# Layer 1 of a two-layer graph network on Trainium2: padded slots carry a row number past the table, and the gathers are given a bound

### Which function is being tuned?

```python
h = relu(layernorm(x)); x = x + L0(h)           # L0: mean over edges, two 128x128 products, relu
h = relu(layernorm(x)); x = x + L1(h)

def L1(h):                                       # rows = src, cols = dst
    q = (h[rows] @ Wq.T + bq).reshape(-1, 8, 16)
    k = (h[cols] @ Wk.T + bk).reshape(-1, 8, 16)
    v = (h[cols] @ Wv.T + bv).reshape(-1, 8, 16)
    att = einsum('ehd,ehd->eh', q, k) / sqrt(16)
    e = exp(clip(att, -10, 10))
    s = segment_sum(e, rows)
    out = segment_sum((e / (s[rows] + 1e-8))[..., None] * v, rows) + h
    return layernorm(out) * gamma + beta
```

### What was edited?

Pads of the sorted slots are copied from a small table that held 1 to 128 (rows 1 to 128, lane 0). It now holds 8191 everywhere (row 8191, lane 0). The last row of `kv_table` is 6271. The gathers of layer 1 get that row as a bound, and an index above it is skipped, without an error: its partition of `kv` keeps what it had. So that this is a finite number, the ring `kv` is set to zero once, by VectorE in the node phase. `kv` is reserved from the start of the node phase for this, and to make room for it `lane_n` shares its bytes with `n_i` and `r_i`; VectorE, which writes all three, waits for its own writes of them first.

```diff
+    no_row = sbp(sorting, "no_row", [P, P], FP32)
...
-    CONSTS = 12
+    CONSTS = 13
...
-                sp.dma_start(slots_at[BINS * CAPT:BINS * CAPT + P, :], iota1[:, :].bitcast(I32)).then_inc(s_zero, 16)
+                sp.dma_start(slots_at[BINS * CAPT:BINS * CAPT + P, :], no_row[:, :].bitcast(I32)).then_inc(s_zero, 16)
...
+                c_pool.inc(g.memset(no_row[:, :], 8191.0))
...
+    kv = sbp(layer1, "kv", [P, RING1, G, 2 * D], FP32)
...
-        n_i = sbp(phase, "n_i", [P, 4 * P], I32)
-        r_i = sbp(phase, "r_i", [P, 4 * P], I32)
-        lane_n = sbp(phase, "lane_n", [P, TT, P], BF16)
+        nr_i = sbp(phase, "nr_i", [P, 8 * P], I32)
+        n_i, r_i = nr_i[:, 0:4 * P], nr_i[:, 4 * P:8 * P]
+        lane_n = nr_i[:, 0:TT * P // 2].bitcast(BF16).rearrange("p (c s) -> p c s", s=P)
...
+                v.wait_ge(s_di, len(quads))
+                v.wait_ge(s_r1, len(quads))
                 v.tensor_copy(lane_n[:, :, :], n_n).then_inc(s_lane, 1)
                 for k in range(NODE_STEPS + 1):
                     for lag, stage in ((0, update), (1, scale)):
                         if 0 <= k - lag < NODE_STEPS:
                             stage(k - lag)
+                    if k == 3:
+                        c.inc(v.memset(kv[:, :, :, :], 0.0))
...
-        kv = sbp(phase, "kv", [P, RING1, G, 2 * D], FP32)
...
                         g.indirect_dma_start(out=kv[:, r, i, :], out_offset=None, in_=kv_d,
-                                             in_offset=bass.IndirectOffsetOnAxis(dst_i[:, t:t + 1], 0))\
+                                             in_offset=bass.IndirectOffsetOnAxis(dst_i[:, t:t + 1], 0),
+                                             bounds_check=NODE_SLOTS - 1, oob_is_err=False)\
                          .then_inc(s_gk[r], 16)
```

### Where does the old version spend its time?

One profiled execution on the slowest core, in us unless ns is written; L12 is line 12 of the kernel. 1 busy time (PEld: TensorE's weight loads), 2 busy tenths in 40 slices (PEclk: granted clock), 3 DMA queues, 4 the chain that ended last, 5 costly groups with the idle time before them and its releaser, 6 DMA issues. The chain is left out here.

```text
span 4425.2 us, 71751 instructions
## 1 busy us (share of the span) xinstructions
PE 2423.8 (55%) x17659; PEld 2066.2 (47%) x17659; DVE 3022.5 (68%) x8484; ACT 1907.9 (43%) x5540; POOL 3277.5 (74%) x3337
## 2 busy tenths in 40 slices
PE   6655555555555555444456655555555655555553
PEld 4444444444444444433335554555455554555552
DVE  8767667667667667655365777777777777777777
ACT  5343643643653553644554333333333333333334
POOL 4777777777777777777756777777777777777776
PEclk9656666666666666756567778777878778788776
DMA  4332332332332332333444444444444444444443
GB/s 123 92 99 76 103 99 76 104 99 76 104 96 76 105 97 76 104 97 93 98 122 137 133 132 130 132 133 130 132 132 132 131 132 132 132 130 132 133 130 89
DMA packets 258615, 495.79 MB, mean 112 GB/s; under 512 B 73683, under 2 KB 168395, under 8 KB 258220
## 3 DMA queue, kind: packets, MB, share of 16 engines
q0 software_dynamic: 153968, 371.50, 30.5%
q1 hardware_dynamic: 102544, 117.41, 9.4%
q10 hardware_dynamic: 1708, 2.30, 0.2%
HBM read 471.43 MB, written 59.32 MB: 120 GB/s over the span
## 5 line engine op out<-in xcount | busy, mean ns | idle before, releaser
L541 POOL DMA_INDIRECT got<-hk_table,dst x1563 | 1629.0, 1042 | 510.6 <-issue 464.3
L1577 POOL DMA_INDIRECT kv<-kv_table,dst_i x1611 | 1527.8, 948 | 500.5 <-issue 490.9
L1059 PE MATMUL bank<-got,oh 128*128 x2187 | 592.5, 281 | 956.7 <-issue 381.9
L1715 PE MATMUL bank<-qs,ohT 128*128 x3222 | 643.8, 351 | 861.6 <-DVE prod L1597 826.2
L800 DVE TENSOR_TENSOR acc<-acc,bank 128x129 f32 x2187 | 634.9, 290 | 660.0 <-PE bank L1061 221.4
L1715 PEld LDWEIGHTS bank<-qs,ohT 128*128 128x128 f32 x3222 | 537.7, 248 | 969.9 <-issue 701.4
L1059 PEld LDWEIGHTS bank<-got,oh 128*128 128x128 bf16 x2187 | 279.5, 128 | 1074.8 <-issue 873.1
L1163 ACT ACTIVATE away<-iota,negx 128x128 bf16<-128x128 f32 x2187 | 707.3, 386 | 0.0
L1683 ACT ACTIVATE wv_s<-att 128x24 f32<-128x24 f32 x537 | 119.6, 223 | 1267.7 <-DVE wv_s L1618 1209.2
L1169 ACT ACTIVATE oh<-away 128x384 bf16<-128x384 bf16 x733 | 383.2, 523 | 588.4 <-PE bank L1061 547.2
L1725 PE MATMUL bank<-wv_s,oh_f 128*128 128x136 f32 x3222 | 624.6, 345 | 7.2 <-DVE wv_s L1618 7.1
(11 more groups left out here) (240 smaller groups left out, 2954.7 us busy)
## 6 DMA issues: line engine op xcount, KB each, us to landing
lane_r<-lane_of_slot SPq DMA_DIRECT2D x269, 192.0 KB, 3.3
slots_by_bin<-sorted_chunk SPq DMA_DIRECT2D x637, 61.0 KB
kv<-kv_table,dst_i POOLq DMA_INDIRECT x1611, 2.8
got<-hk_table,dst POOLq DMA_INDIRECT x1563
kv_table<-new_kv SPq DMA_DIRECT2D x12, 512.0 KB, 2.9
hk_table<-hk POOLq DMA_DIRECT2D x6, 772.0 KB, 5.3
own_part<-oh SPq DMA_DIRECT2D x24, 128.0 KB, 1.8
out<-o SPq DMA_DIRECT2D x12, 256.0 KB
```

The source lines that it names most:

```text
L541: g.indirect_dma_start(out=got[:, (tile0[k] + t) % RING0, :], out_offset=None, in_=hk_d, in_offset=bass.IndirectOffsetOnAxis(dst0[:, k % 2 ...
L1059: t.matmul(o, w, low, start=True, stop=False)
L1577: g.indirect_dma_start(out=kv[:, r, i, :], out_offset=None, in_=kv_d, in_offset=bass.IndirectOffsetOnAxis(dst_i[:, t:t + 1], 0))\
L1715: ins = t.matmul(bank[1 + u % 3][:, i * D:(i + 1) * D], ohT[:, u % 4, i * P:(i + 1) * P], rows[i], start=True, stop=True)
```

### How fast was the old version?

| what | value |
|---|---|
| median of 3 runs | 4431.17 us (4420.56 to 4431.25) |
| the profiled execution's own time | 4426.95 us |
| its span | 4425.2 us |
| granted TensorE clock, mean | 0.711 |
| GpSimd busy | 3277.5 us, 74% |
| VectorE busy | 3022.5 us, 68% |
| TensorE matmul busy | 2423.8 us, 55% |
| ScalarE busy | 1907.9 us, 43% |
| first and last start of a layer 1 gather | 2348.1 and 4365.8 us |

### What did the forecast say?

The prediction took GpSimd's issue of the layer 1 gathers as the bound, unchanged by skipping; 4431 us plus 5 us for clearing the ring gave 4436 us. It predicted 4437 us, between 4412 and 4525.

### What happened to the run time?

New time over old: 1.0204, so slower.

| | before | after |
|---|---|---|
| median | 4428.23 us (4420.56 to 4431.25, 4 runs) | 4515.62 us (4513.67 to 4516.87, 4 runs) |
| the profiled execution's own time, its span | 4426.95, 4425.2 us | 4516.76, 4515.0 us |
| layer 1 gathers, first and last start | 2348.1, 4365.8 us | 2354.8, 4456.3 us |
| last gather's start to the end of the span | 59.4 us | 58.7 us |

The change made the kernel slower: ratio 1.0204, 95% interval 1.0187 to 1.022, so whether it is 2% or a little less stays open and that it is slower does not. The two profiled executions differ by 89.8 us in span, and the times of the layer 1 gathers cut this into three parts: the first gather starts 6.7 us later, the gather loop is 2101.5 - 2017.7 = 83.8 us longer, and the tail is 0.7 us shorter.

A forecast was written before the change was run, and what follows sets the result against it.

The forecast's parts named there:

- likeliest case: Whole kernel: no change that counts, 4437 us predicted; chance of no change 0.45.
- What sets the pace: Layer 1 edge phase: GpSimd's 1611 gathers set the pace, each 949 + 303 ns, about 1.25 us.
- the saved transfers are off the path: Layer 1 gathers: 6,208 rows (3%) no longer moved save no time, since the next gather does not wait for landing.
- a skipped index leaves GpSimd's 949 ns as they are: Layer 1 gathers: a skipped index is still read and compared, so 949 ns and 303 ns were expected to stay.
- The strongest way to the other side: Layer 1 gathers: operand load or per-index comparison adds 50 ns each, 81 us, about 4517 us; chance of slower 0.42.
- The opposite case: Layer 1 gathers: busy time in proportion to rows described saves 46 us, less 5: 4390 us; chance of faster 0.13.
- The clearing of the ring: VectorE after node step 3: clearing 9,216 columns takes 7 us, of which about 5 us arrive at the first gather.

### Why the prediction's likeliest case was wrong and its range held

**The main cause.** A gather that is given a bound occupies GpSimd for about 52 ns longer, and GpSimd's gathers set the pace of the edge phase of layer 1. Giving the bound to the 1,611 gathers and changing nothing else, with no index past it, made the kernel 1.93% slower (4503.2 us against 4418.94 us; interval 1.77 to 2.08%). Its gathers took 998 ns, and 2096.9 us from first to last; without the bound, on the same chip, they took 946 ns and 2012.6 us.

**What sets the pace: right.** The prediction took GpSimd's 949 ns a gather and 303 ns between two for the limit of the edge phase. The time between two is nearer 305 ns (490.9 us over 1,610 gaps, once the 9.6 us ahead of the first gather are left out), and it stood after the change (490.4 us). The time of a gather went from 948 to 1001 ns, and the loop grew by 83.8 us, which is 1,610 x 52 ns. With another 14 ns a gather, from a bound that reports errors, it grew by 22.8 us more, 1,610 x 14 ns. The other engines only waited: VectorE's idle time ahead of its product of queries and keys rose from 442.3 to 517.5 us.

**That the saved transfers are off the path: right.** With a bound of 0, so that nearly every row was skipped and the attention of layer 1 left out, the kernel took 4509.18 us, while its gather loop moved 3.16 MB in a stretch of 1.9 ms where the kernel before moved 198.79 MB. The 6.3 MB that the change itself saved could bring nothing; all that shows is a tail shorter by 0.7 us: from the last gather's start to the end it is 58.7 us in each kernel that skips its pads and 59.3 to 59.4 us in each that does not.

**That a skipped index leaves GpSimd's 949 ns as they are: wrong.** This is the step that failed, and with it the forecast of 4437 us and no change. It looked at what is skipped (a row no longer moved) and took the price of the check for nothing. The runs show that the price hangs on the option alone: 998 ns with no row out of bounds, 998 ns with nearly all of them out of bounds, 1.00 us each for 22 of the last gathers, whose tiles held only pads. The Trainium skill, in DMA: Bandwidth & Descriptors, section SWDGE vs HWDGE vs iDMA, states that a DMA issued from GpSimd has its descriptors computed by code that runs on GpSimd's cores. The trace agrees as far as it goes: GpSimd is busy for each gather, by the same 998 ns at 371.50 MB moved in all and at 163.73 MB.

**The strongest way to the other side: the price right by luck, half of its reason wrong.** The prediction priced a dearer gather at 50 ns x 1,611 = 81 us, 4517 us; 52 ns and 4515.62 us were measured, and the range held because this rival stood in it. No row gave the 50 ns, so that it came so near is luck; what was sound was to multiply it by the number of gathers. As reasons it named an operand to load or a comparison for each index. The operand is loaded, by a move of 29 ns for each gather, but the sequencer makes these moves a dozen gathers ahead. With a single move ahead of the loop the gathers took 2096.8 us from first to last and the kernel 4512.75 us, 2.15% above the kernel before; with all 1,611 moves and the bound as the only change the gathers took 2096.9 us on the same chip. So the time lies inside the gather. Whether it is a comparison for each of the 128 indices or one fixed step was not tried, since every gather here has 128 of them. A bound that reports an index past it as an error costs 14 ns more (1012 ns, 4525.9 us in a single run), though none was past it.

**The opposite case, busy time in proportion to the rows: wrong.** It gave 4390 us for 3% fewer rows. Nearly 100% fewer changed nothing: a gather took the same 998 ns. The number of packets on the queue stayed at 153,968 in every kernel. A gather of 128 rows has 48 of them, so this does not show what becomes of the single row.

**The clearing of the ring: right in place, too small in size.** The prediction had 7 us for the memset and 5 us of it at the first gather. It took 7.74 us with 1.87 us lost ahead of it, and 8.6 us arrived (6.7 us in the start of the first gather, in an execution whose node phase began 1.9 us earlier). From ScalarE's first root of the phase to the first gather it was 69.6 to 70.0 us in the four kernels that clear the ring and 61.3 to 62.1 us in the four that do not. With the clearing and the moved buffers but no bound the kernel was 0.21% slower (interval 0.12 to 0.31%). The estimate counted 1.8 us of slack on ScalarE in its favour and did not count the idle time ahead of the memset; 1.87 + 7.74 - 1.8 gives 7.8 us. The Trainium skill, in VectorE: DVE Perf Modes, section Zero memsets can be issued as uint32 (trn2), states that a memset takes one cycle per element; by the clock of 0.96 GHz that the page gives for the engine, 9,216 elements are an estimate of 9.6 us. The trace agrees if its 1.87 us of idle time and its 7.74 us of memset are taken together, 9.61 us; the 7.74 us alone are less.

### What carries over to other kernels?

Where one engine issues indirect gathers back to back, price every option of the gather by the number of gathers and not by the number of rows that it treats: here 52 ns x 1,611 bought the skipping of 3% of the rows, which saved nothing. Rows that nobody uses are free as long as the DMA engines have room (46% busy here) and the next gather does not wait for them; to save time at pads one has to issue fewer gathers, since one that skips all of its rows takes as long as any other. A constant operand that the sequencer loads ahead was no cost here, so loading it once ahead of the loop won nothing.

### What did the runs show of the hardware that was not expected?

- A bound adds 51 to 53 ns to a 128-row indirect gather, for rows of 772 bytes and of 1 KB alike: from 948 to 1001 ns in the change, from 946 to 998 ns in layer 1 on one chip, from 947 to 998 ns in layer 0 on another. The form that reports errors takes 1012 ns, 65 ns more than the 947 ns of gathers without a bound in the same run.
- Skipping rows does not lower the number of packets: 153,968 on the software queue at 371.50, 365.17 and 163.73 MB. A gather with nearly all of its rows skipped landed after 2.2 us and not 2.8.
- GpSimd's sequencer runs about 16 us ahead of the gathers that it hands over (its last move starts at 4440.4 us, the last gather at 4456.3 us), and register moves between them took no time from the engine.
